# An attention and expert kernel: seven projections run ahead, the connectivity chain behind three quarters of the first norm, one scatter per unit in front of the weighted values

**Profile.** How to read it: one execution, slowest core, us unless ns; L and a number is a source line. 1 busy time by engine, 2 the same in 40 slices (tenths; PEclk the granted TensorE clock), 3 DMA queues, 4 the chain that set the end, 5 groups by cost and what they waited for, 6 DMA issues and landing times.

```text
span 655.4 us, 13500 instructions
## 1 busy us (share of the span) xinstructions
PE 519.8 (79%) x3792; PEld 487.5 (74%) x3793; DVE 467.4 (71%) x1055; ACT 331.2 (51%) x637; POOL 342.0 (52%) x370
## 2 busy tenths in 40 slices
PE   7996999999989866767510999999999999997000
PEld 2775889999888756666410999999999999997000
DVE  6559788888888888884455677766766766774493
ACT  1563344444444322222311867767767767773394
POOL 2204556578878787878672033433433433434285
PEclk9897999999999978877755899999999999999555
DMA  9336101111122122211257223323323323311793
GB/s 316 54 66 170 33 32 34 33 49 66 65 61 66 61 65 63 65 59 57 74 158 199 64 65 99 95 67 96 94 66 96 95 66 96 95 54 62 285 360 141
DMA packets 38907, 63.02 MB, mean 96 GB/s; under 512 B 9389, under 2 KB 27696, under 8 KB 38224
## 3 DMA queue, kind: packets, MB, share of 16 engines
q1 hardware_dynamic: 30240, 42.23, 21.6%
q0 software_dynamic: 6816, 18.69, 8.5%
q10 hardware_dynamic: 1808, 1.58, 1.0%
HBM read 34.12 MB, written 26.83 MB: 93 GB/s over the span
## 4 chain that ended last, share of the span: by engine, by line
PE 52%; POOL 22%; issue 13%; DVE 6%; DMA 4%; ACT 2%; SPq 0%; POOLq 0%; DVEq 0%; ACTq 0%
POOL wval L711 8%; POOL rows_in L849 8%; PE psC L686 6%; PE psC L691 6%; PE psC L687 6%; PE psC L1434 5%; PE psA L1407 5%; PE psA L668 3%; PE psA L670 3%; PE psA L669 3%; PE psB L670 3%; PE psB L668 3%; PE psB L669 3%; PE psT L637 3%; PE psC L1407 2%
## 5 line engine op out<-in xcount | busy, mean ns | idle before, releaser
L596 POOL DMA_INDIRECT rows_back<-ysb,K x78 | 92.9, 1191 | 165.6 <-DVE K L540 149.0
L1434 PE MATMUL psC<-con,wval 128*128 128x128 f32 x896 | 114.0, 289 | 30.9 <-POOL wval L711 30.9
L1434 PEld LDWEIGHTS psC<-con,wval 128*128 128x128 f32 x896 | 110.8, 205 | 33.8 <-issue 33.8
L711 POOL TENSOR_TENSOR wval<-fw,V 128x1792 f32<-128x1792 f32 x32 | 103.2, 3246 | 25.6 <-DVE fw L1035 24.1
L686 PE MATMUL psC<-w2l,hTh 128*128 x312 | 77.3, 281 | 0.9 <-issue 0.9
L687 PE MATMUL psC<-w2h,hTh 128*128 x312 | 77.1, 280 | 0.0
L849 POOL DMA_INDIRECT rows_in<-Q,slots x64 | 64.1, 1002 | 23.6 <-issue 23.3
L521 DVE TENSOR_TENSOR w1l<-w1r,w1h 128x1024 fp32r<-128x1024 f32 x39 | 47.8, 1225 | 30.6 <-issue 29.8
L983 DVE TENSOR_TENSOR prod<-psB,K 128x1792 f32<-128x1792 f32 x32 | 64.3, 2015 | 6.3 <-ACT psB L1302 5.1
L995 DVE TENSOR_REDUCE raw<-prod 128x112 f32<-128x1792 f32 x32 | 63.2, 2001 | 0.0
L686 PEld LDWEIGHTS psC<-w2l,hTh 128*128 128x128 f32 x312 | 58.8, 188 | 1.1 <-issue 1.1
(11 more groups left out here) (209 smaller groups left out, 1258.6 us busy)
## 6 DMA issues: line engine op xcount, KB each, us to landing
xg<-rows_in SPq DMA_DIRECT2D x39, 258.0 KB, 2.7
yp<-rows_back SPq DMA_DIRECT2D x16, 512.0 KB, 4.8
xs<-in_x SPq DMA_DIRECT2D x4, 1024.0 KB, 11.1
w1r<-in_w SPq DMA_DIRECT2D x8, 512.0 KB, 3.6
w2r<-in_w SPq DMA_DIRECT2D x8, 512.0 KB
out_x<-fin SPq DMA_DIRECT2D x8, 512.0 KB, 2.7
rows_in<-fill SPq DMA_DIRECT2D x11, 258.0 KB, 5.0
rows_back<-ysb,K POOLq DMA_INDIRECT x78, 2.6
```

What stands on the lines that cost most here:

```text
L596: nc.gpsimd.indirect_dma_start(rows_back, bass.IndirectOffsetOnAxis(ap=xid[:, k, b:b + 1], axis=0), ysb[:, k, b, :], None).then_inc(s_yst[ ...
L711: return on.tensor_tensor(wval[:, c, lo * D:hi * D].rearrange("p (a d) -> p a d", d=DH), fw[:, c, lo * H:hi * H].rearrange("p (a o) -> p a ...
L1434: mm = nc.tensor.matmul(psW[:, (i * C + c) * P:(i * C + c + 1) * P], wval[:, c, w * D + i * P:w * D + (i + 1) * P], ident, start=(w == 0), ...
```

**Old kernel.**

- median of three runs: 658.2 us
- profiled execution: 657.27 us, span 655.4 us, mean granted clock 0.898
- PE busy: 519.8 us (79%)
- DVE busy: 467.4 us (71%)
- ACT busy: 331.2 us (51%)
- POOL busy: 342.0 us (52%)
- chain that ended last: PE 52%, POOL 22%, issue 13%, DVE 6%
- POOL wval L711, 32 operations: 103.2 us busy, idle before them 25.6 us, 24.1 us of it ended by DVE's fw
- POOL rows_in L849, 64 scatters: 64.1 us busy, 1002 ns each

**Task.**

```python
xn = layernorm(x)                                   # first norm
Q, K, V = xn @ wq.T, xn @ wk.T, xn @ wv.T           # projections
scores = einsum('bhld,bhlwd->bhlw', Q, Kw) / sqrt(16)
attn = softmax(scores)                              # over the window of 7
h = gelu(pos @ cw1 + cb1); h = gelu(h @ cw2 + cb2)
conn = softmax(h @ cw3 + cb3)                       # connectivity: one weight per head and window place
fw = attn * conn; fw = fw / (fw.sum(-1) + 1e-9)
x = x + layernorm((fw @ Vw) @ wo.T + bo)
...
y = layernorm(x)                                    # third norm
gates, experts = top 2 of softmax(y @ gate)
out = x + layernorm(sum over the 2 experts of gate_e * (relu(y @ W1_e + b1_e) @ W2_e + b2_e))
```

**Patch.** PE: the number of units projected ahead of the loop goes from 6 to 7, each a step sooner (lag 1 in place of 2), and the transposes of the next unit go between the query and the key projection of the present one. ACT: the norm, the evacuation of the transposes and the connectivity steps go to other places in the list, and the first copy of the queries stands at the head of its step. DVE: the last quarter's norm statistics go into the connectivity chain, where it waits for the exponential, and the split of the output bias goes behind it. POOL: of the four scatters of a step, the fourth is sent in the next step, in front of the weighted values.

```diff
@@ -724,7 +724,7 @@
         SMALL = 6 + 3
         HALVES = 2
         halo_rows = [(b * SEQP + n * SEQP // 2, SEQP // 2 - n) for b in range(B) for n in range(HALVES)]
-        AHEAD = 6
+        AHEAD = 7
         is_ahead = lambda w: isinstance(w, int) and w < AHEAD
...
-            def send(u, g, n):
-
-                for i in range(G):
+            def send(u, g, n, some):
+
+                for i in some:
                     nc.gpsimd.indirect_dma_start(
                         rows_in, bass.IndirectOffsetOnAxis(ap=slots[:, g, n, i:i + 1], axis=0),
                         Q[:, ds((u - 1) * C + i, 1), :].rearrange("p o d -> p (o d)"),
                         None).then_inc(s_scat[g], 16)
 
-            def scatter(u, k):
-                if k % 2 == 1:
-                    apart(pool, (s_slots, u + 1), (s_first, u + 1), (s_xn2, u + 1))
-                    send(u, k // 2, 0)
-                elif not (isinstance(u, int) and u == 0):
-                    send(u - 1, (k // 2 + 1) % 2, 1)
+            def scatter(some):
+                def stage(u, k):
+                    if k % 2 == 1:
+                        if 0 in some:
+                            apart(pool, (s_slots, u + 1), (s_first, u + 1), (s_xn2, u + 1))
+                        send(u, k // 2, 0, some)
+                    elif not (isinstance(u, int) and u == 0):
+                        send(u - 1, (k // 2 + 1) % 2, 1, some)
+                return stage
 
             pool.wait_ge(s_cn, 15)
-            run_steps(pool, NU, [(6, weigh_exp), (8, rstd3), (6, values), (7, rstd2),
-                                 (10, scatter)], 4, NU)
-            send(NU - 1, (NU // 2 + 1) % 2, 1)
+            run_steps(pool, NU, [(6, weigh_exp), (8, rstd3), (11, scatter(range(G - 1, G))),
+                                 (6, values), (7, rstd2), (10, scatter(range(G - 1)))], 4, NU)
+            send(NU - 1, (NU // 2 + 1) % 2, 1, range(G))
             stage5_pool(pool)
...
-            for i, n in enumerate((3, 0, 1, 2)):
-                ln1(i, n)
-
-
             def put(a):
                 return nc.vector.tensor_copy(bo3[:, :, :], a.rearrange("p (o d) -> p o d", o=1)
                                              .to_broadcast([3, C, D]))
 
+            for i, n in enumerate((3, 0, 1)):
+                ln1(i, n)
             v.wait_ge(s_small, 16 * SMALL)
-            put(bo_raw).then_inc(s_bo, 1)
-            v.wait_ge(s_bo, 1)
-            nc.vector.scalar_tensor_tensor(bo_mid, bo3[:, 0, :], later(0), bo_raw, ALU.mult,
-                                           ALU.add).then_inc(s_bo, 1)
-            v.wait_ge(s_bo, 2)
...
-
-
...
+            ln1(3, 2)
...
                                     ALU.mult).then_inc(s_cn, 1)
+            put(bo_raw).then_inc(s_bo, 1)
+            v.wait_ge(s_bo, 1)
+            nc.vector.scalar_tensor_tensor(bo_mid, bo3[:, 0, :], later(0), bo_raw, ALU.mult,
+                                           ALU.add).then_inc(s_bo, 1)
...
+            put(bo_low).then_inc(s_bo, 1)
             v.wait_ge(s_cnp, 2)
...
+            def evac_qkv_ahead(w, k):
+                if is_ahead(w):
+                    evac_qkv(w, k)
+
+            def evac_qkv_then(w, k):
+                if not is_ahead(w):
+                    evac_qkv(w, k)
+
+            def first_q(u, k):
+                if isinstance(u, int) and u == 0:
+                    queries(u)
+
             def copy_q(u, k):
+                if not (isinstance(u, int) and u == 0):
+                    queries(u)
+
+            def queries(u):
                 act.wait_ge(s_qs, u + 3)
                 need(act, s_prod, C * u)
...
+            def gelu(n):
+                act.wait_ge(s_cn, 3 * n + 2)
+                nc.scalar.activation(cn[:, 5, :], cn[:, 4, :], ACT.Gelu).then_inc(s_cna, 1)
+
             def connect(w, k):
-
+                if isinstance(w, int) and w in (2, 3):
+                    gelu(w - 2)
+
+            def connect_exp(w, k):
                 if isinstance(w, int) and w == 3:
-                    for n in range(2):
-                        act.wait_ge(s_cn, 3 * n + 2)
-                        nc.scalar.activation(cn[:, 5, :], cn[:, 4, :], ACT.Gelu).then_inc(s_cna, 1)
-                elif isinstance(w, int) and w == 4:
                     act.wait_ge(s_cn, 11)
                     nc.scalar.activation(crow[:, 2, :], crow[:, 1, :], ACT.Exp).then_inc(s_cna, 1)
 
-            run_steps(act, NU, [(1, evac_xT_ahead), (0, norm1_ahead), (2, evac_qkv), (9, norm3),
-                                (1, evac_xT_then), (8, shift_x), (9, evac_x2T), (6, expo),
-                                (7, evac_attT), (9, evac_logits), (5, copy_q), (13, w2_high),
-                                (0, norm1_then), (0, connect)])
+            run_steps(act, NU, [(5, first_q), (0, norm1_ahead), (0, evac_xT_ahead), (0, connect),
+                                (2, evac_qkv_then), (9, norm3), (1, evac_xT_then), (8, shift_x),
+                                (9, evac_x2T), (6, expo), (7, evac_attT), (9, evac_logits),
+                                (5, copy_q), (13, w2_high), (1, evac_qkv_ahead), (0, connect_exp),
+                                (0, norm1_then)])
...
-            def turn_x(w, k):
+            def turn_first(w, k):
+                if isinstance(w, int) and w == 0:
+                    turn(w)
+
+            def turn_then(w, k):
+                if not is_ahead(w):
+                    turn(w)
+
+            def turn(w):
                 pe.wait_ge(s_xn, C * w + C)
...
             def qkv(w, k):
                 pe.wait_ge(s_xT, w + 1)
+                if isinstance(w, int) and w == 0:
+                    pe.wait_ge(s_wq, 16)
...
                 need(pe, s_qs, w)
                 project(psQ, 0).then_inc(s_q, 1)
+                if is_ahead(w) and is_ahead(w + 1):
+                    turn(w + 1)
                 need(pe, s_ks, w)
...
             def out_product(u, k):
+                if isinstance(u, int) and u == 0:
+                    pe.wait_ge(s_w, 32)
+                    pe.wait_ge(s_bo, 5)
...
 
-                if isinstance(w, int) and w == 2:
+                if isinstance(w, int) and w == 1:
...
-                elif isinstance(w, int) and w == 3:
+                elif isinstance(w, int) and w == 2:
...
-                    pe.wait_ge(s_w, 32)
-                    pe.wait_ge(s_bo, 5)
-
-            pe.wait_ge(s_wq, 16)
 
             APART = 8
-            run_steps(pe, NU, [(1, turn_x), (2, qkv_ahead), (7, window_sum(0)), (9, turn_x2),
+            run_steps(pe, NU, [(0, turn_first), (1, qkv_ahead), (1, turn_then), (7, window_sum(0)), (9, turn_x2),
                                (7, window_sum(1)), (9, logits), (10, count_pairs), (7, out_product),
                                (1, qkv_then), (2, connect)], 2, NU)
```

More of the change, by code:

```diff
@@ L964, in _ @@
                                     ALU.mult).then_inc(s_cn, 1)
+            put(bo_raw).then_inc(s_bo, 1)
+            v.wait_ge(s_bo, 1)
+            nc.vector.scalar_tensor_tensor(bo_mid, bo3[:, 0, :], later(0), bo_raw, ALU.mult,
+                                           ALU.add).then_inc(s_bo, 1)
+            v.wait_ge(s_bo, 2)
+            put(bo_mid).then_inc(s_bo, 1)
+            v.wait_ge(s_bo, 3)
+            nc.vector.scalar_tensor_tensor(bo_low, bo3[:, 0, :], later(1), bo_mid, ALU.mult,
+                                           ALU.add).then_inc(s_bo, 1)
+            v.wait_ge(s_bo, 4)
+            put(bo_low).then_inc(s_bo, 1)
             v.wait_ge(s_cnp, 2)
```

**Estimate beforehand.** TensorE was taken to bound from about 57 to 131 us, POOL from 134.86 to 301.50 us. 658.2 less 5 (start) less 9 (scatter) is 644; 1 us allowed for new small waits gives 645 us, range 639 to 652.

**Outcome.** Change in run time: -2.3%.

The changed kernel takes 643.32 us (median of four runs, 642.37 to 643.73) where the kernel before, in four runs beside it, takes 658.29 us (657.67 to 659.03). The ratio is 0.9768, with a 95% interval of 0.9752 to 0.9783: about 15.0 us, or 2.3%, faster. The profiled execution took 643.43 us with a span of 641.6 us, 13.8 us under the span before.

The account below looks back on a forecast made before the run.

Parts of the forecast that it names:

- 5 us for the start: Before the loop on TensorE: the wait ahead of the transposes goes and most is kept, 4 to 6 us, summed as 5.
- 9 for the scatter: Ten units on POOL: a scatter moved into the wait for DVE's attention weights gains 8 to 10 us, summed as 9.
- The step on the first products: At the start: the earlier connectivity chain brings the first products forward by about 1 us, inside the 4 to 6.
- The removed wait of TensorE: Before the transposes at 56.77 us: TensorE's 6.21 us wait for the norm goes, most of it kept, 4 to 6 us.
- The scatter in POOL's wait: POOL, 134.86 to 301.50 us: a scatter put in its waits saves about 1.0 us per unit, 16.66 to 15.6.
- the short wait: POOL's 1.02 us wait for DVE's attention weights in one unit; a scatter there sticks out about 0.25 us or somewhat more.
- the long one: POOL's 2.03 us wait for DVE's attention weights in the next unit; a scatter put there is hidden.
- over ten units that is 8 to 10 us: POOL's stretch from 134.86 to 301.50 us: about 1.0 us less per unit on average, in all ten units.
- The way to the other side: Scatter delays values beyond its length, 0.3 us more per unit, and nothing gained ahead: 661 us; chance of slower 0.04.

**Why the prediction was right in its time and wrong in its split.**

**The total.** Predicted were 645 us with a range of 639 to 652, and 643.32 us were measured. Both sources of gain that the prediction named were the real ones, but their sizes were wrong in opposite directions: 5 us for the start and 9 for the scatter, where the traces show 9.0 us up to unit 5 and 5.7 us from there to unit 15. That the sum came within 2 us is luck: an error of 4 us one way and one of 3.3 the other nearly cancelled.

**The main cause.** In the traces the larger part of the 15 us is the new start: TensorE projects seven units ahead without its 6.21 us wait, and the first products begin 3.42 us earlier. With the start changed and the scatters as before, unit 5 (of 0 to 15) begins its weighted values on POOL at 126.10 us, in place of 134.86. The moved scatter is the second part: alone, it takes 5.2 us out of units 5 to 11 (94.99 in place of 100.17 us) and nothing at the start. Alone, the start measured 650.5 us and the scatter 651.2 us, against 657.6 us for the kernel before, so the measured times do not tell which part is larger.

**The step on the first products was mis-sized.** The prediction gave the earlier connectivity chain about 1 us, inside the 4 to 6. DVE's first products of queries and keys began 3.42 us earlier (42.57 in place of 45.99 us), and the first weighted values followed by 3.40. DVE may start them only behind the last small product of the connectivity chain, which TensorE works right behind the fourth unit's projections, at 44.32 us before and 40.90 after; the products follow it by 1.67 us in both. So it is TensorE's list that held them, and the prediction counted neither that nor how much sooner these projections end (the first starts at 14.82 in place of 18.63 us). In the changed kernel TensorE still waits 0.91 us for the weighted values of unit 1, so what the first products gain counts there in full; no run delays them alone. With the Gelus and the exponential put back late on ACT the first products began 8.2 us later, TensorE's first window sum 9.3 us later, and the kernel took 650.5 us in place of 643.3.

**The removed wait of TensorE was the right mechanism, kept more fully than said.** The prediction said that TensorE's wait of 6.21 us before the transposes at 56.77 us goes, and gave the start 4 to 6 us. TensorE idled because the norm stood behind the exponential in ACT's list; in the changed kernel that wait is gone, seven units are projected before the first window sum (TensorE's sum of the weighted values of a unit), and unit 5 is 8.99 us earlier. With six units ahead in place of seven, and nothing else undone, the window sum of unit 1 came at 76.1 us in place of 70.0, unit 5 at 131.9 in place of 125.9, and the kernel took 646.7 us. So 6.1 of the 8.99 us hang on the seventh projection, and only 2.9 come without it. The prediction counted idle time only. TensorE also worked slowly behind these idle stretches: with six units ahead the first window sum took 9.22 us in place of 6.41, at a granted clock of 0.69, and in the kernel before a projection behind the 6.21 us took 4.94 in place of 3.62 us.

**The scatter in POOL's wait was right for six units.** The prediction said that a unit of 16.66 us would become 15.6. Units 5 to 11 went from 16.70 to 15.83 us each, 0.87 less where 1.0 was said. The scatter fills the short wait, of 1.02 us, and the values then follow without any wait; of the long one, of 2.03 us, 0.49 us stayed. The prediction took 0.96 us and 0.30 us of issue for it, 1.26; standing by itself it takes 1.06 us, with about 0.5 us before it.

**The step that failed is "over ten units that is 8 to 10 us".** It took the pace of the middle for the end. Units 11 to 15 gained 0.48 us in all. There the projections have run out, TensorE waits 3.7 to 5.4 us for the first weighting, and its granted clock is 0.79 over these units, which mixes full speed (2.4 GHz) and half (1.2). The first of a unit's two window sums then takes 5.2 to 6.3 us in place of 3.3. It delays the logits, DVE and the next attention weights, and the moved scatter can't shorten that. In the kernel before, the first sum was slow as well, though less (4.7 to 5.6 us, granted clock 0.85), and the chain that ended last stayed on POOL's scatters. With the new start and the four scatters together as before, the sums took 5.9 to 6.3 us in units 11 to 14, the chain went through them, and the four units took 67.6 us in place of 66.5: so the scatter is not what slows them. The test of the clock was to add work: 8 unneeded products a unit raised the granted clock from 0.79 to 0.97, brought the four units from 66.0 to 62.5 us, and the kernel to 637.6 us. With 16 added products the clock was 1.00, but TensorE was busy without a pause and the kernel took 641.6 us, not told apart from the changed kernel. The Trainium skill says of this clock, in "TensorE: Matmul & The Clock Gate", Part 1, that "the default state is throttled, and activity releases the throttle"; the traces agree, with 0.79 and 0.97 for the same useful work.

**The way to the other side did not come.** The forecast's adverse case was a scatter that delays the values by more than it saves. With the scatter moved and nothing else changed the six middle units gained 5.2 us. Units 11 to 15 did take 67.8 us in place of 66.5, a loss of 1.35 us; their first sums took 5.9 to 6.3 us. The new start without the moved scatter lost 1.11 us there with sums as slow, so the loss goes with the slow sums and not with the reason given.

**What stays open.** The parts alone gain 6.6 and 6.0 us by the ratios, 12.6 together, and the whole change 15.0. The intervals of the three allow 1.0 to 1.2 us each. In the traces most of the gap lies in units 11 to 15, where the new start by itself lost 1.11 us, the moved scatter by itself 1.35, and both together gained 0.48. Why the first sums there are slower in some kernels than in others (4.7 to 5.2 us before, 5.2 to 6.0 in the changed kernel, 5.9 to 6.3 in the two parts) was not tested. Some of the gap may be the start: the first query projection took 1.99 us in most profiled executions of the new start and 3.78 us, at half clock, in one, whose first weighted values came 2.5 us later (57.28 in place of 54.77). The profiled execution of the new start without the moved scatter was its fastest, 647.8 us where the median is 650.5; whether the slower ones were of this kind was not traced. Nor is it shown why the stretch behind unit 15, where the kernels are alike, varied from 351.4 to 354.8 us.

**What to carry to other kernels.**

When a pipeline's pace in the middle is known, do not multiply it over the last units: look at which engine runs out of work there, and whether its next short task is on the chain. At a pipeline's start, trace what the first operation of the pacing engine waits for, through every engine's list, and count every later start from it. Work that is put into a wait pays only as long as the wait is there in every unit: the scatter of 1.26 us brought 0.87 us a unit in the middle and 0.12 at the end. And a wait of TensorE can cost more than its length: look at the granted clock and the length of the next task behind it.

**What the runs showed of the hardware that was not expected.**

Useless work made the kernel faster: TensorE's granted clock over the last four units rose from 0.79 to 0.97 with 8 added products a unit, the first window sum fell from between 5.2 and 6.3 us to 3.36 us in most units, and the kernel from 643.3 to 637.6 us. Not all were cured. In that run one sum that followed a wait of 2.36 us still took 4.84 us, while another behind the same wait took 3.36 (timeline):

```profile
239.82 4.84 PE L1466 MATMUL psC<-con,wval 128*128 128x128 f32 x28 [2.36 <-POOL wval L711]
...
271.05 3.36 PE L1466 MATMUL psC<-con,wval 128*128 128x128 f32 x28 [2.36 <-POOL wval L711]
```

The same clock makes the start uneven: over the eight passes below it was 0.50, and 1.00 over those of the changed kernel. In the profiled execution of the run with 16 added products, which has the same start as the changed kernel, ACT's first table load came 0.82 us later (11.80 in place of 10.98), the first projection began at 15.64 in place of 14.82, and its first eight passes took 3.78 us in place of 1.99:

```profile
15.64 3.78 PE L1437 MATMUL psA<-wqkv,early 128*128 128x256 f32 x8 [0.68 <-ACT early L1265]
```

A shift of 0.8 us became 2.5 us at the first weighted values.
